# Attention on one core: score products on half of the array, and a new order of transfers

**Trace summary.** One profiled execution on the slowest core, in us unless ns is written; L12 is line 12 of the kernel. 1 busy time (PEld: TensorE's weight loads), 2 busy tenths in 40 slices (PEclk: granted clock), 3 DMA queues, 4 the chain that ended last, 5 costly groups with the idle time before them and its releaser, 6 DMA issues. The chain is left out here.

```text
span 2713.4 us, 50793 instructions
## 1 busy us (share of the span) xinstructions
PE 2259.9 (83%) x14828; PEld 1676.6 (62%) x14828; DVE 1959.7 (72%) x5225; ACT 1442.1 (53%) x2918; POOL 1277.1 (47%) x1094
## 2 busy tenths in 40 slices
PE   6568998899999997768997999569998789979990
PEld 5535555555555554657776777457777667768870
DVE  6666676667676765769886777368888698867775
ACT  4204455455554553657774666344544578656660
POOL 3352131222123212535874556457776277845671
PEclk8758999999999988889898999789999889989995
DMA  2022212212221222430114666311000111347756
GB/s 68 15 31 40 28 26 36 38 25 31 36 33 26 37 32 38 154 116 19 42 46 166 234 229 232 119 32 31 23 23 0 36 34 46 123 165 239 242 201 186
DMA packets 140590, 222.37 MB, mean 82 GB/s; under 512 B 21326, under 2 KB 100992, under 8 KB 129883
## 3 DMA queue, kind: packets, MB, share of 16 engines
q1 hardware_dynamic: 122203, 185.46, 25.4%
q0 software_dynamic: 18176, 34.14, 3.7%
HBM read 136.75 MB, written 57.32 MB: 72 GB/s over the span
## 5 line engine op out<-in xcount | busy, mean ns | idle before, releaser
L955 DVE TENSOR_REDUCE attn_rowmax<-psum 128x1 f32<-128x512 f32 (+3 forms) x748 | 457.3, 637 | 258.2 <-PE psum L796 255.1
L740 ACT ACTIVATE attn_probs<-psum 128x512 f32<-128x512 f32 (+1 forms) x704 | 384.9, 560 | 460.0 <-PE psum L859 449.8
L794 PE MATMUL psum<-attn_ks,attn_qs 72*128 72x512 bf16 (+3 forms) x1088 | 311.8, 322 | 32.8 <-DVE attn_rowmax L955 25.9
L857 PE MATMUL psum<-attn_qs,attn_ks 75*128 75x512 bf16 (+3 forms) x1024 | 288.1, 313 | 31.7 <-issue 19.3
L796 PE MATMUL psum<-attn_mask_qk,attn_ident_b 128*128 128x128 bf16 x1088 | 223.0, 230 | 0.0
L1293 POOL DMA_INDIRECT experts_answers<-ffn1a_y_rows,ffn1a_out_row x156 | 163.7, 1049 | 120.9 <-ACT ffn1a_y_rows L1363 80.8
L655 POOL TENSOR_TENSOR attn_rstd<-attn_var_eps,minus_half 128x4 f32<-128x4 f32 x18 | 18.3, 1018 | 422.5 <-DVE attn_var_eps L932 422.5
L1293 POOL DMA_INDIRECT experts_answers<-ffn1b_y_rows,ffn1b_out_row x156 | 163.9, 1051 | 111.5 <-ACT ffn1b_y_rows L1363 71.2
L859 PE MATMUL psum<-attn_mask_kq,attn_ident_b 128*128 128x128 bf16 x1024 | 205.1, 225 | 0.0
L794 PEld LDWEIGHTS psum<-attn_ks,attn_qs 72*128 72x128 bf16 x1088 | 111.9, 103 | 134.4 <-DVE attn_rowmax L955 83.0
L1661 DVE TENSOR_TENSOR ffn1a_hl<-ffn1a_h,ffn1a_hh 128x1024 fp32r<-128x1024 f32 x142 | 174.0, 1225 | 10.9 <-issue 0.4
(11 more groups left out here) (425 smaller groups left out, 6423.6 us busy)
## 6 DMA issues: line engine op xcount, KB each, us to landing
ffn1a_w_ring<-experts_packed SPq DMA_DIRECT2D x39, 1026.5 KB, 5.1
ffn1b_w_ring<-experts_packed SPq DMA_DIRECT2D x39, 1026.5 KB, 5.1
attn_qs<-attn_qparts SPq DMA_DIRECT2D x216, 64.0 KB
attn_ks<-attn_kparts SPq DMA_DIRECT2D x216, 64.0 KB
ffn1a_x_in<-experts_slots SPq DMA_DIRECT2D x39, 264.0 KB, 4.9
ffn1b_x_in<-experts_slots SPq DMA_DIRECT2D x39, 264.0 KB, 4.7
gla_answers<-experts_answers SPq DMA_DIRECT2D x32, 256.0 KB, 3.1
ffn1b_h<-experts_answers SPq DMA_DIRECT2D x16, 512.0 KB, 5.8
```

What stands on the lines that cost most here:

```text
L740: act.activation(probs[:, slot_of(j), 0:n], ps_exp[j % 2][:, 0:n], ACT.Exp, scale=SCALE).then_inc(exp_ready, 1)
L794: pe.matmul(out, qs[k][0:K_QK, 4 * g + hh, qt * P:(qt + 1) * P], ks[k][0:K_QK, 4 * g + hh, 0:n_keys], start=True, stop=False)
L857: pe.matmul(out, ks[k][:, 4 * g + hh, kt * P:(kt + 1) * P], qs[k][:, 4 * g + hh, kt * P:N], start=True, stop=False)
L955: dve.tensor_reduce(rowmax[:, NT - 1 - w, h:h + len(heads)], score_bank(n, j)[:, 0:len(heads) * width_of(w)].rearrange("p (a c) -> p a c", ...
```

**Timings so far.**

| | us |
|---|---|
| median of 3 runs | 2709.38 (2708.05 to 2712.74) |
| profiled execution | 2715.44, span 2713.4 |
| TensorE matmuls busy | 2259.9 (83%) |
| VectorE busy | 1959.7 (72%) |
| ScalarE busy | 1442.1 (53%) |
| GpSimd busy | 1277.1 (47%) |
| TensorE busy from 300 to 1000 us | 636.3 of 700 |

**Computes.**

```python
Q, K = (apply_rope(Q), apply_rope(K))
scores = jnp.einsum('bhqd,bhkd->bhqk', Q, K) / jnp.sqrt(jnp.float32(d_k))
scores = jnp.where(causal, scores, -jnp.inf)
attn = jax.nn.softmax(scores, axis=-1)
out = jnp.einsum('bhqk,bhkd->bhqd', attn, V)
```

**Patch.** A row stack shrinks to 48 rows (51 with the maxima), without its padding, and two heads share a buffer column: even heads lie on partitions 0 to 63, odd heads on 64 to 127. Each stacking transfer becomes two, one for each side, and so does a maxima transfer. The exponent product and the score product of one step use opposite sides. A mask becomes two matmuls with 64 rows and 64 columns a head, each for all heads of a unit at once. TensorE's loop over sequences is written out instead of being a loop of the chip. SyncE issues the maxima transfer of the first half ahead of the stacking of that half. The units are listed by halves of eight heads (22 each), and the cleared parts of the stacks are smaller.

```diff
-    K_QK = 72
+    K_QK = len(PAIRS) * DH
     K_ALL = K_QK + 3
-    FILLS = [(w, (h,)) for w in range(2) for h in range(4)] + [(2, (0, 1)), (2, (2, 3)), (3, (0, 1, 2, 3))]
+    ROWS = P // 2
+    side_of = lambda h: h % 2
+    FILLS = ([(w, (h,)) for w in range(2) for h in range(4)] + [(2, (0, 2)), (2, (1, 3)), (3, (0, 2, 4, 6)), (3, (1, 3, 5, 7))]
+             + [(w, (h,)) for w in range(2) for h in range(4, 8)] + [(2, (4, 6)), (2, (5, 7))])
+    SCORES = [FILLS[l ^ 1] for l in range(len(FILLS))]
...
-        qs = [sb(f"qs{k}", [K_ALL, H, N], BF16) for k in range(2)]
-        ks = [sb(f"ks{k}", [K_ALL, H, N], BF16) for k in range(2)]
+        qs = [sb(f"qs{k}", [P, H // 2, N], BF16) for k in range(2)]
+        ks = [sb(f"ks{k}", [P, H // 2, N], BF16) for k in range(2)]
...
                     for n, pair in enumerate(PAIRS):
-                        sp.dma_start(stacks[k][n * DH:(n + 1) * DH, f * HALF:(f + 1) * HALF, :],
-                                     parts[side][f * P // 2:(f + 1) * P // 2, pair[side], :]).then_inc(stack_in[f], 16)
+                        for r in range(2):
+                            at, of = r * ROWS + n * DH, f * ROWS + r * ROWS // 2
+                            sp.dma_start(stacks[k][at:at + DH, f * HALF // 2:(f + 1) * HALF // 2, :],
+                                         parts[side][of:of + ROWS // 2, pair[side], :]).then_inc(stack_in[f], 16)
...
                     for f in range(2):
+                        if f == 0:
+                            maxima(0, 1 - k, i * 2 + (k + 1))
                         sp.wait_ge(exp_psum, (i * 2 + k) * UNITS + (f + 1) * UNITS // 2)
                         stack(f, k, i * 2 + (k + 3))
-                        if f == 0:
-                            maxima(0, 1 - k, i * 2 + (k + 1))
...
+            def products(out, stationary, moving, k, rows, fill, base, tile_of, spread_of):
+                w, heads = fill
+                n, r = width_of(w), side_of(heads[0])
+                for a, hh in enumerate(heads):
+                    at = (base + hh) // 2
+                    last = pe.matmul(out[:, a * n:(a + 1) * n], stationary[k][r * ROWS:r * ROWS + rows, at, tile_of(w)],
+                                     moving[k][r * ROWS:r * ROWS + rows, at, spread_of(w)], start=(a == 0), stop=False)
+            def mask(out, table, fill, part, at):
+                w, heads = fill
+                n, r = width_of(w), side_of(heads[0])
+                tile = out[:, 0:len(heads) * n].rearrange("p (a c) -> p a c", c=n)[:, :, at:at + ROWS]
+                rows = slice(r * ROWS, (r + 1) * ROWS)
+                return pe.matmul(tile, table[rows, part, 0:P], along(table[rows, part, P:P + ROWS], 1, len(heads)),
+                                 start=False, stop=(part == 1))
...
-            with pe.Fori(0, BODIES) as i:
-                for k in range(2):
-                    s = i * 2 + k
+            for s in range(NB):
+                k = s % 2
...
-                        exponent(j)
-                        score(1 - k, s + 1, j)
+                    exponent_free(j)
+                    exponent_products(j)
+                    score_free(s + 1, j)
+                    score_products(1 - k, s + 1, j)
+                    for part in range(2):
+                        exponent_mask(j, part)
+                        score_mask(s + 1, j, part)
```

More of the change, by code:

```diff
@@ L496, in attention_stage @@
     PAIRS = ((0, 0), (0, 1), (1, 0), (0, 2), (2, 0), (1, 1))
-    K_QK = 72
+    K_QK = len(PAIRS) * DH
     K_ALL = K_QK + 3
-    FILLS = [(w, (h,)) for w in range(2) for h in range(4)] + [(2, (0, 1)), (2, (2, 3)), (3, (0, 1, 2, 3))]
+    ROWS = P // 2
     GROUPS = H // 4
-    UNITS = GROUPS * len(FILLS)
+    HALF = H // 2
+    side_of = lambda h: h % 2
+    FILLS = ([(w, (h,)) for w in range(2) for h in range(4)] + [(2, (0, 2)), (2, (1, 3)), (3, (0, 2, 4, 6)), (3, (1, 3, 5, 7))]
+             + [(w, (h,)) for w in range(2) for h in range(4, 8)] + [(2, (4, 6)), (2, (5, 7))])
+    SCORES = [FILLS[l ^ 1] for l in range(len(FILLS))]
+    RING = len(FILLS)
+    UNITS = 2 * RING
+    G_END = (12, RING)
+    WIDE = 10
     width_of = lambda w: (NT - w) * P
-    HALF = H // 2
-    RING = len(FILLS)
-    slot_of = lambda j: j % (2 * RING)
     E_MAXIMA, E_LAST_O, E_TOKENS, E_OUT, E_TURN, E_Q, E_K, E_V, E_HALF = 2, 3, 5, 7, 9, 11, 15, 19, 25
@@ L510, in attention_stage @@
     V_MAXIMA, V_LAST_O, V_NORM, V_OUT, V_Q, V_K, V_HALF, V_HALF_READ = 3, 4, 5, 8, 12, 16, 22, 26
-    E_O, A_O, V_O = (21, 30, 40), (14, 25, 36), (23, 32, 42)
+    E_O, A_O, V_O = (21, 30, 41), (16, 26, 38), (23, 32, 43)
     V_W = 32
@@ L528, in attention_stage @@
         ident_b = sb("ident_b", [P, P], BF16)
-        mask_qk = sb("mask_qk", [P, P], BF16)
-        mask_kq = sb("mask_kq", [P, P], BF16)
+        mask_qk = sb("mask_qk", [P, 2, P + ROWS], BF16)
+        mask_kq = sb("mask_kq", [P, 2, P + ROWS], BF16)
         stats = sb("stats", [P, NT, 6])
@@ L540, in attention_stage @@
         v_new = sb("v_new", [P, NT, P])
-        qs = [sb(f"qs{k}", [K_ALL, H, N], BF16) for k in range(2)]
-        ks = [sb(f"ks{k}", [K_ALL, H, N], BF16) for k in range(2)]
+        qs = [sb(f"qs{k}", [P, H // 2, N], BF16) for k in range(2)]
+        ks = [sb(f"ks{k}", [P, H // 2, N], BF16) for k in range(2)]
         v_aug = [sb(f"v_aug{k}", [P, NT, H, V_W]) for k in range(2)]
         rowmax = sb("rowmax", [P, NT, H])
-        mparts = [sb(f"mparts{f}", [P, NT, P // HALF, HALF], BF16) for f in range(2)]
+        mparts = [sb(f"mparts{f}", [P, NT, P], BF16) for f in range(2)]
         mT = [sb(f"mT{f}", [3 * HALF, N], BF16) for f in range(2)]
-        probs = sb("probs", [P, 2 * RING, N])
+        probs = sb("probs", [P, RING, N])
         oT = sb("oT", [P, N])
@@ L589, in attention_stage @@
         ps_o = [m.psum[:, 4, :], m.psum[:, 5, :]]
-        is_first = lambda n: isinstance(n, int)
+        is_first = lambda n: isinstance(n, int) and n == 0
         score_bank = lambda n, j: (ps_score + ps_exp)[j % 4] if is_first(n) else ps_score[j % 2]
@@ L596, in attention_stage @@
         BODIES = NB // 2
-        BLOCKS = 2 * len(PAIRS)
+        BLOCKS = 2 * 2 * len(PAIRS)
         N_WEIGHTS = 16 * 8
@@ L613, in stack @@
                     for n, pair in enumerate(PAIRS):
-                        sp.dma_start(stacks[k][n * DH:(n + 1) * DH, f * HALF:(f + 1) * HALF, :],
-                                     parts[side][f * P // 2:(f + 1) * P // 2, pair[side], :]).then_inc(stack_in[f], 16)
+                        for r in range(2):
+                            at, of = r * ROWS + n * DH, f * ROWS + r * ROWS // 2
+                            sp.dma_start(stacks[k][at:at + DH, f * HALF // 2:(f + 1) * HALF // 2, :],
+                                         parts[side][of:of + ROWS // 2, pair[side], :]).then_inc(stack_in[f], 16)
             def maxima(f, k, n):
                 sp.wait_ge(mT_ready, n * 2 + (f + 1))
-                sp.dma_start(qs[k][K_QK:K_ALL, f * HALF:(f + 1) * HALF, :], mT[f][:, :]).then_inc(m_in[f], 16)
+                for r in range(2):
+                    sp.dma_start(qs[k][r * ROWS + K_QK:r * ROWS + K_ALL, f * HALF // 2:(f + 1) * HALF // 2, :],
+                                 mT[f][r * 3 * HALF // 2:(r + 1) * 3 * HALF // 2, :]).then_inc(m_in[f], 16)
             sp.wait_ge(stacks_set[0], 4)
@@ L632, in _, with set_stacks, set_values @@
                     for f in range(2):
+                        if f == 0:
+                            maxima(0, 1 - k, i * 2 + (k + 1))
                         sp.wait_ge(exp_psum, (i * 2 + k) * UNITS + (f + 1) * UNITS // 2)
                         stack(f, k, i * 2 + (k + 3))
-                        if f == 0:
-                            maxima(0, 1 - k, i * 2 + (k + 1))
             for f in range(2):
                 sp.wait_ge(stack_in[f], 16 * BLOCKS * (NB + 2))
[L639 to L649, removed]
+            sp.wait_ge(m_in[0], 32 * (NB + 1))
+            sp.wait_ge(m_in[1], 32 * NB)
+        def set_stacks(engine, k):
+            for r in range(2):
+                engine.memset(ks[k][r * ROWS + ROWS // 2:(r + 1) * ROWS, :, :], -1.0).then_inc(stacks_set[k], 1)
+        def set_values(engine, k):
+            engine.memset(v_aug[k][:, :, :, :], 0.0).then_inc(stacks_set[k], 1)
+            engine.drain()
+            engine.memset(v_aug[k][:, :, :, DH:DH + 1], 1.0).then_inc(stacks_set[k], 1)
         @block.gpsimd
@@ L676, in _ @@
             inverse_std(1)
-            set_stacks(pool, 0, ((ks, -1.0),), True)
+            set_values(pool, 0)
             split(1, None, (0,))
@@ L680, in _ @@
             split(1, None, (1,))
-            set_stacks(pool, 1, ((ks, -1.0),), True)
+            set_values(pool, 1)
             split(2, 1)
@@ L734, in _ @@
                     for j in range(UNITS):
-                        g, (kt, heads) = j // RING, FILLS[j % RING]
+                        f, (kt, heads) = j // RING, FILLS[j % RING]
```

(164 more changed lines are left out.)

**Effect.** Change in run time: +3.0%.

The changed kernel took 2787.27 us (median of 4 runs, 2782.87 to 2794.39) against 2708.72 us for the kernel before, a ratio of 1.0296 with a 95% interval of 1.0264 to 1.0328: 79 us slower. The forecast was 2665 us, with 2740 us as its upper end.

The account below looks back on a forecast made before the run. TensorE, closely followed by VectorE, set the pace; afterwards the stacking chain would bound a sequence: 31.5 + 0.8 + 18.3 = 50.6 us, 2.7 less, sixteen times 43 us, giving 2665 us, between 2595 and 2740 us.

Parts of the forecast that it names:

- The chain: Attention loop, next sequence's scores need the stacks: 31.5 + 0.8 + 18.3 = 50.6 us a sequence, 2.7 less than before.
- first link: Start of a sequence to unit 26's maxima ready: estimated 38 us before the change, 31.5 us afterwards.
- some 0.25 us of each unit was to come off: Attention units: of TensorE's fall from 0.56 to about 0.3 us, only about 0.25 us comes off, VectorE becoming the limit.
- run side by side: Exponent and score products on different array halves: if concurrent, a unit falls from 0.56 to about 0.3 us on TensorE.
- The 38 us: Estimated time into a sequence, before the change, at which the maxima of unit 26 of 44 are ready.
- VectorE's 637 ns as the coming limit: Attention units: one row maximum takes 637 ns, so VectorE becomes the limit of a unit.
- an issue at 0.65 us: SyncE's stacking queue: one transfer issued in about 0.65 us, so 24 take 15.6 us, 18.3 us with the landing tail.
- the longer stacking at the start of the stage and the shorter memsets roughly cancel: Start of the attention stage: longer stacking and the memsets roughly cancel, leaving the gain of 43 us for sixteen sequences.
- The rival named: Stacking queue: half-size transfers take as long as whole ones, 23.8 us for 24; 56 us a sequence, about 2755 us; slower 0.24.

**Why the prediction was wrong.**

**Main cause.** The change doubled the number of stacking transfers on SyncE's one queue and let them start behind the maxima. 24 issues of 0.72 us are 17.3 us for a half of the heads, and the next sequence can't score before they land. With twelve transfers of the same bytes to a half (each onto 16 partitions instead of 8, so that the rows don't hold the parts that belong there), and everything else as changed, the kernel took 2659.3 us instead of 2787.3: the number of issues is worth 128 us, more than the whole loss of 79. The order is part of it: put back alone, it brought 2733.9 us, since the stacking starts earlier, but the maxima then wait behind the same issues. With twelve transfers the order made no difference (2660.5 us with the old order, 2659.3 with the new one).

**The chain was the right one, its first link mis-sized.** The forecast added three times: from the first scores to the maxima of unit 26 (31.5 us), a maxima transfer (0.8), and 24 issues with their landing (18.3), 50.6 us a sequence. The trace shows 36.1 us from the first score product to the copied maxima (563.91 to 600.01 us), 1.7 us until the waiting maxima transfers are issued (two now, one for each side) and stacking starts, and 19.1 us from the first stacking issue to the next sequence's score product: 56.9 us, and 57.16 as the mean. The sum forecast a gain of 2.7 us and there was a loss of 3.7. Of the 6.4 us of error, 4.6 lie in the first link.

**The step that failed: some 0.25 us of each unit was to come off.** By that step the 27 units up to the maxima would take 31.5 us instead of 38. The two products do run side by side and a unit falls from 0.56 to 0.29 us on TensorE, as forecast. But from the first score product to the copied maxima these units with their other work took 35.4 us before (480.42 to 515.81, below), 36.1 us after, and 35.8 us with twelve transfers, where nothing waits for the stacks: nothing came off. (The 38 us was an estimate, 2.6 us too long; by luck that hid a part of the miss.)

```profile
480.14 0.39 PE L857 MATMUL psum<-attn_qs,attn_ks 75*128 75x512 bf16 x1
480.42 0.38 PE L794 MATMUL psum<-attn_ks,attn_qs 72*128 72x512 bf16 x1
...
515.41 0.40 DVE L974 COPY attn_mT<-psum 24x512 bf16<-24x512 bf16 x1
```

The kernel gives each kind of product only two banks of PSUM, where VectorE or ScalarE reads it, so a row of units goes at the pace of a row maximum (636 ns) or an exponential (about 560 ns), and 0.56 us of TensorE was already about that pace. The forecast named VectorE's 637 ns as the coming limit and still took 0.25 us off; the limit left almost nothing to take. It was shown by shortening, on the kernel with twelve transfers: with half the exponential's columns the time didn't fall (51.05 against 51.29 us a sequence) and TensorE's waits moved to VectorE; with half the columns of the maxima as well a sequence took 45.48 us, 5.6 less, of which 4.3 remain when stretches of the same granted clock are compared. Both consumers hold the units: with ScalarE shortened, VectorE alone was enough to hold them (VectorE shortened alone was not tried).

**The clock hid what little did come off.** Between 300 and 1000 us the mean granted clock was 0.95 before, 0.85 after and 0.90 with twelve transfers. The same two stretches of a sequence at the same clock, before and then with twelve transfers (stretch, length, busy us and instructions of TensorE, its weight loads, VectorE, ScalarE and GpSimd, granted clock, DMA share, GB/s): the 23 units up to the copy of a first half's maxima, and the 21 units behind it.

```profile
269.20:300.63 31.43, 29.50 (x239) 18.19 (x238) 21.06 (x43) 14.45 (x29) 11.92 (x11) 0.89 0.12 17
569.33:591.11 21.78, 20.12 (x206) 11.90 (x204) 15.95 (x40) 12.69 (x25) 1.02 (x1) 1.00 0.41 54
```

```profile
616.30:646.53 30.23, 25.84 (x265) 15.06 (x263) 20.29 (x43) 14.05 (x29) 11.88 (x11) 0.89 0.03 8
544.55:565.01 20.46, 16.80 (x230) 9.31 (x227) 15.79 (x40) 12.68 (x26) 1.02 (x1) 1.00 0.22 73
```

So without the long queue 1.2 and 1.3 us come off, together 0.06 us a unit and not 0.25. In most sequences the first stretch ran at 0.94 to 1.00 before (31.1 to 28.9 us) and at 0.83 with twelve transfers (30.9 us), and nothing is left of its gain.

At 0.50, the level of 1.2 GHz, the changed kernel runs for 12 us after each wait for the stacks. With unused products put into that wait the mean clock rose from 0.85 to 0.91 and the kernel took 2776.3 us, 11 less, which the spread of the runs covers. But the wait is not the only occasion: with twelve transfers TensorE is at 0.50 from 514 to 520 us and at 0.57 in the mean from 534 to 538, without any wait for stacks. What this costs can be read inside one kernel: with twelve transfers the first stretch takes 30.2 us at 0.89 and 30.9 at 0.83. That is 0.7 us a sequence, where the long queue costs 5.9 (57.16 against 51.29 us): a small cost beside it.

**Smaller misses.** The forecast priced an issue at 0.65 us, which the times given for it don't yield: 12 from 512.6 to 521.7 us are 0.76 us each (the other rows, 3.92 us for 6, do). It measured 0.72. That the longer stacking at the start of the stage and the shorter memsets roughly cancel was wrong: the first exponent product came at 222.9 us instead of 210.5, because the first maxima, copied by 204.2 us, wait until 219.8 behind the 24 issues of the third stacking. At the end, from the last exponent product to the first transfer of the next stage, it is 29.2 us instead of 17.3; the last stacking, which nothing reads, is still being issued until 1151.7 us. These two make 24 us of the difference between the traces (the stage ends at 1156.6 instead of 1079.4 us), the loop from the first to the last exponent product the other 53.

**The rival named came near by luck.** Its way to end slower, 56 us a sequence and 2755 us in all, was that 24 half-size transfers take the queue twice the 11.9 us that 12 whole ones took from the first issue to the last byte, 23.8 us. They took 19.1 us, of which 17.3 are issue. The sum came out near 57.16 us because it also had the first link at 31.5 instead of 36.1 us; the two errors cancel.

**What stays open:** the written-out loop and the new order of the units were not tried by themselves. With twelve transfers they stand in a kernel that is 1.75% faster than before, so they don't explain the loss; but the loop may well be most of what that kernel gains, which is not shown. Before, TensorE stood still before the first exponent product of every second sequence, where its loop over two sequences turns, 7 times and 19.3 us between 300 and 1000 us, with nothing in the profile that it waited for (one such row below). Sequences without this gap take 21.8 us for the second stretch, those with it 24.3 to 26.3, which is 1.5 us a sequence in the mean, of the 2.1 that the kernel with twelve transfers gains.

```profile
535.01 0.39 PE L857 MATMUL psum<-attn_qs,attn_ks 75*128 75x512 bf16 x1 [2.49 <-issue]
```

**What to carry to other kernels.**

When a change halves the size of transfers, count issues, not bytes: one queue gives one issue in about 0.7 us here, and a chain of 24 takes 17.3 us, almost a third of a sequence. Before crediting an engine with a shorter step, ask at what pace the engines that empty its two banks go; if that pace is already the step's, the gain is a longer wait. And an issue that waits for a semaphore holds back all that stands behind it in its queue (53 us here: 2787.3 against 2733.9 with the order put back), so what is put ahead should be ready first.

**What was not expected of the hardware.**

An issue costs about the same for half the bytes: 0.72 us for 32 KB, and 0.63 to 0.84 us for 64 KB. The busy share of the DMA engines did not measure what they moved: the stacking before moved 78 GB/s at a share of 0.54 (514 to 524 us), the changed one 47 GB/s at 0.14 (554 to 562 us), and twelve transfers onto 16 partitions each 82 GB/s at 0.25 (546 to 556 us). The Trainium skill, "DMA: Bandwidth & Descriptors", section "Why a DMA increments its semaphore by 16 and not by 1", says that the number of engines that a transfer is spread over follows from its outermost sizes. As an estimate by that page, transfers onto 8 partitions use 8 of the 16 engines and those onto 16 partitions all of them. The shares don't bear this out: 8 of 16 engines could not show more than 0.50, and the kernel before shows 0.54 with transfers onto 8 partitions; no run here shows single engines.
